# Third attention stage of a language-model tower: z ahead of the scores, third norm turned unsplit, exponentials last

## The chip, the cores and the metric

The kernel runs on one core of one Trainium2 chip. Its time is the device time of one execution in microseconds (us); a smaller time is better. Engines: TensorE (PE, matmuls; its weight loads are listed as PEld), VectorE (DVE), ScalarE (ACT), GpSimd (POOL) and SyncE (SP). Each engine works through its own instructions in the order in which they are written; they meet through semaphores alone.

## The reference, cut to what matters

A tower of two layers works on 32 sequences of 128 tokens, 192 wide, in float32. The change lies in the second layer's attention, with 16 heads:

```
h  = ...                                         # after layer 0
e  = layernorm(h)                                # the kernel's third norm
for each head: qe = e @ Wqk.T ; scores = e @ qe.T ; ak = softmax(scores)
               hk = (ak @ e) @ Wvk.T             # 12 columns a head
h  = h + concat(hk)
h  = h + ffn(layernorm(h))                       # the kernel's fourth norm
```

Matrix products run on operands that are split into a high part in a rounded float32 format (F32R) and a low part, the rest; so a product is made of several matmuls.

## The kernel before, in words

The attention stage is the function `attend`. A substep n (0 to 63, two per sequence) handles one sequence and eight of its heads (a half). The name z stands for `e @ Wqk` of a pair of sequences: each substep makes z for two sequences and four heads, two substeps make it for a half, and the scores of the next two substeps use it. Substeps are written out for a prologue and an epilogue; in between a loop runs eight of them in each turn. Every engine has a loop of its own over the same substeps, and what it does in a substep stands there in a fixed order:

- PE: scores of n into banks 0 and 1 (10 matmuls of 512 columns, L1085 to L1091); z for substep n + 2 into banks 2 to 4 (30 matmuls of 256 columns, L1101 to L1105, strips in the order 2, 0, 1); into bank 6 the transposes of the third norm (four, L1113, in two of four substeps) or of the fourth (two, L1121 and L1122, in the other two); value products of n - 1 (L1131); the transposes back of n - 2 (L1141); router and value projections now and then.
- ACT: exponentials of bank 0 (four, L1174, one a head, with row sums); high copies of z strip 2 (two, L1186 and L1187); exponentials of bank 1 (four); high copies of strips 0 and 1 (L1184); copies out of bank 6 (L1192 for the third norm, L1198 and L1199 for the fourth); copy of the head outputs (`ot`, L1203).
- DVE: negated row maxima of both score banks (two, L1220), on which the exponentials wait; the third norm (L1227, L1230) or the fourth (L1236), by turns; the residual of layer 0's experts (L1242); low parts of z strip 2 (L1254, L1256), each the bank less its high copy; the reciprocal of the row sums (L1261); low parts of strips 0 and 1 (L1250); statistics (L1265), the values times the reciprocal (L1272), copies and additions out of bank 5 (L1282, L1289, L1292), more statistics (L1297, L1302).
- POOL: variance plus epsilon and its power (L1048, L1051); the split of the third norm into high and low part (L1058, L1060); copies for the next stage (L1068, L1069).

A score bank is free for the next scores once its exponentials are done (`exped`); a z bank once its low part is subtracted (`z_out`); bank 7 of the value products once `ot` is copied (`ot_out`).

Of the kernel before, what the change touches and what calls it, by code (L numbers as in the profile page):

```python
# [17 lines left out]
P = 128  # L18
SEQS, S, D = 32, 128, 192
# [922 lines left out]
def attend(nc, k, A, ctx):  # L942
# [23 lines left out]
    e3, e3s = w.take(2, 2 * P), w.take(2, 2, 2 * P)  # L966
# [14 lines left out]
    split, t3_in, t3_out, vk_in, vk_out = (sem("d_" + n) for n in ("split", "t3_in", "t3_out", "vk_in", "vk_out"))  # L981
# [48 lines left out]
    with nc.Block() as block:  # L1030
        @block.gpsimd
        def _(pool):
# [9 lines left out]
            for g, c in substeps(pool):  # L1042
# [29 lines left out]
        def _(pe):  # L1072
            pe.wait_ge(vz_set, 2)
            for g, c in substeps(pe):
# [3 lines left out]
                if on(n):  # L1078
                    e, zz = et[:, slot], z[half]
                    for odd in range(2):  # L1080
                        o = bank[odd][:, :].rearrange("p (a b) -> p a b", a=HP)
                        high, low, b = (zz[:, i, odd, :, cols] for i in range(3))
                        wait(pe, exped[odd], n)
                        pe.wait_ge(high_out[odd], n - j + HG)
                        pe.matmul(o, e[:, AH, cols], high, start=True, stop=False)  # L1085
                        pe.matmul(o, e[:, AL, cols], high, start=False, stop=False)
                        pe.wait_ge(z_out[2], n - j + HG)
                        pe.matmul(o, e[:, BH, cols], b, start=False, stop=False)
                        pe.matmul(o, e[:, BL, cols], b, start=False, stop=False)
                        pe.wait_ge(z_out[odd], n - j + HG)  # L1090
                        pe.matmul(o, e[:, AH, cols], low, start=False, stop=True).then_inc(s_in[odd], 1)  # L1091
# [24 lines left out]
                q, r = seq_behind(g, c, 4)  # L1116
                if q is not None:
                    pe.wait_ge(ln4[4], q + 1)
                    wait(pe, t4_out, 2 * q)
                    wait(pe, t3_out, seqs_until(g, c + 4))  # L1120
                    pe.transpose(bank[6][:, 0:S], e4[:, r % 2, 0:DA], k.ident)  # L1121
                    pe.transpose(bank[6][0:DB, S:2 * S], e4[:, r % 2, DA:D], k.ident).then_inc(t4_in, 1)  # L1122

# [37 lines left out]
        def _(act):  # L1161
            act.wait_ge(ones_set, 2)
            for g, c in substeps(act):
# [24 lines left out]
                q, r = seq_ahead(g, c, 2)  # L1188
                if q is not None:
# [4 lines left out]
                q, r = seq_behind(g, c, 4)  # L1194
                if q is not None:
                    act.wait_ge(t4_in, q + 1)
                    wait(act, e4_kept, 2 * q)
                    act.copy(e4t[:, r % 2, 0, :], bank[6][:, 0:S]).then_inc(t4_out, 1)  # L1198
                    act.copy(e4t[0:DB, r % 2, 1, :], bank[6][0:DB, S:2 * S]).then_inc(t4_out, 1)  # L1199
                if on(n - 1):  # L1200
# [397 lines left out]
```

## Time and profile before

| | us |
|---|---|
| median of 3 runs | 1104.39 (1102.82 to 1110.21) |
| profiled execution | 1113.55, its span 1111.7 |
| PE busy in the span | 1004.1 (90%) |
| PEld, DVE, ACT, POOL busy | 901.4 (81%), 637.7 (57%), 580.1 (52%), 258.2 (23%) |
| first and last row maxima of the attention | 485.84, 962.49 |

The span is the time from the first to the last instruction of one profiled execution. Busy shares are of that span. A matmul's end is modelled in the profile, so a PE that is shown busy throughout can still be held at a steady distance; idle times and their releasers come from the semaphores. The attention takes up the time from 462 to 977 us, 46% of the span.

### The profile page before, as it was taken

The page shows a single profiled execution, that of the slowest core. Times are in us where ns is not written, and L with a number is a line of the kernel's source. Part 1 is how long each engine was busy: PE and PEld are TensorE (multiplying, and loading weights), DVE is VectorE, ACT ScalarE, POOL GpSimd, SP SyncE. Part 2 cuts the span into 40 slices and gives each one's busy share as a digit, 9 for nine tenths or more (in the row PEclk, how much of TensorE's full clock was granted, in tenths as well). Part 3 has the DMA queues.
Part 4 walks back from the last instruction along what each step waited for, and adds up shares of the span by engine and source line. Part 5 has one row for each costly group of instructions (what it writes and reads, how often), then busy time and mean ns, then how long its engine had stood idle before and what let it go on. Part 6 is the DMA issues. An engine that isn't in the chain of part 4 may idle for free. (4 is left out here: it accounts for less than half of the span.)

```text
span 1111.7 us, 24898 instructions
## 1 busy us (share of the span) xinstructions
PE 1004.1 (90%) x7474; PEld 901.4 (81%) x7475; DVE 637.7 (57%) x1715; ACT 580.1 (52%) x2031; POOL 258.2 (23%) x455
## 2 busy tenths in 40 slices
PE   3999998807999999499999999999999999769998
PEld 2577988706999999388888888889888888549997
DVE  3412677753211111267777777777777776566775
ACT  1322333203334443167777777777777777555662
POOL 7701244454200000245512112212222121100000
PEclk9967999958899999789999999999999999869999
DMA  5646500035111111011100000000000000000001
GB/s 137 184 146 221 172 15 25 30 101 158 34 42 39 42 39 35 25 27 39 38 1 1 0 0 0 0 0 0 0 0 0 0 1 2 1 1 26 26 28 38
DMA packets 37195, 46.55 MB, mean 42 GB/s; under 512 B 5108, under 2 KB 32974, under 8 KB 36370
## 3 DMA queue, kind: packets, MB, share of 16 engines
q1 hardware_dynamic: 26338, 32.17, 9.7%
q0 software_dynamic: 4608, 9.44, 3.0%
q10 hardware_dynamic: 6192, 4.23, 1.1%
q8 instruction: 30, 0.49, 0.2%
q14 instruction: 27, 0.22, 0.1%
HBM read 27.98 MB, written 14.75 MB: 38 GB/s over the span
## 5 line engine op out<-in xcount | busy, mean ns | idle before, releaser
L1174 ACT ACTIVATE wz_a<-bank,attend_free 128x128 f32<-128x128 f32 x512 | 181.0, 366 | 122.3 <-DVE attend_free L1220 120.7
L1101 PE MATMUL bank<-tokens_turned,wz_high_and_b 128*128 128x256 f32 x384 | 108.4, 282 | 0.7 <-ACT tokens_turned L1192 0.7
L1103 PE MATMUL bank<-tokens_turned,wz_low 128*128 128x256 f32 x384 | 108.9, 284 | 0.0
L1102 PE MATMUL bank<-tokens_turned,wz_high_and_b 128*128 128x256 f32 x384 | 108.4, 282 | 0.0
L1104 PE MATMUL bank<-tokens_turned,wz_high_and_b 128*128 128x256 f32 x384 | 108.1, 281 | 0.0
L1105 PE MATMUL bank<-tokens_turned,wz_high_and_b 128*128 128x256 f32 x384 | 107.5, 280 | 0.0
L1174 ACT ACTIVATION_READ_ACCUMULATOR wz_a<-bank,attend_free 128x1 f32 x512 | 104.2, 204 | 0.0
L877 PE MATMUL bank<-turned 128*128 128x128 f32 x468 | 93.2, 281 | 7.6 <-issue 5.5
L907 ACT ACTIVATE turned<-bank 128x384 f32<-128x384 f32 x78 | 37.3, 490 | 119.7 <-PE bank L878 119.7
L1254 DVE TENSOR_TENSOR z<-bank,z 64x512 fp32r<-64x512 f32 x64 | 43.8, 684 | 89.2 <-ACT z L1187 89.2
L1048 POOL TENSOR_TENSOR attend_free<-attend_free,keep 128x1 f32<-128x1 f32 x64 | 12.1, 190 | 350.4 <-DVE attend_free L1302 350.4
L878 PE MATMUL bank<-turned 65*128 65x128 f32 x468 | 92.6, 280 | 0.0
L1250 DVE TENSOR_TENSOR z<-bank,z 128x512 fp32r<-128x512 f32 x128 | 82.5, 686 | 13.8 <-ACT z L1184 13.6
L933 DVE COPY turned<-wide 128x768 f32 x39 | 31.3, 802 | 97.8 <-PE bank L878 93.1
L1220 DVE TENSOR_REDUCE attend_free<-bank 128x4 f32<-128x512 f32 x128 | 82.9, 675 | 3.2 <-PE bank L1091 1.3
L892 PE MATMUL bank<-wide,turned 128*128 x468 | 82.6, 326 | 0.8 <-DVE turned L939 0.8
L877 PEld LDWEIGHTS bank<-turned 128*128 128x128 f32 x468 | 74.1, 196 | 9.2 <-issue 6.2
L892 PEld LDWEIGHTS bank<-wide,turned 128*128 128x128 f32 x468 | 75.0, 190 | 1.1 <-issue 1.1
L1101 PEld LDWEIGHTS bank<-tokens_turned,wz_high_and_b 128*128 128x128 f32 x384 | 72.9, 190 | 3.6 <-ACT tokens_turned L1192 1.1
L1102 PEld LDWEIGHTS bank<-tokens_turned,wz_high_and_b 128*128 128x128 f32 x384 | 72.9, 190 | 2.6
L1104 PEld LDWEIGHTS bank<-tokens_turned,wz_high_and_b 128*128 128x128 f32 x384 | 73.3, 191 | 0.0
L878 PEld LDWEIGHTS bank<-turned 65*128 65x128 f32 x468 | 73.0, 196 | 0.0
(303 smaller groups left out, 2774.8 us busy)
## 6 DMA issues: line engine op xcount, KB each, us to landing
wide<-in_w_e SPq DMA_DIRECT2D x4, 1152.0 KB
sorted_x<-wide SPq DMA_DIRECT2D x1, 3744.0 KB, 14.2
turned<-sorted_x SPq DMA_DIRECT2D x39, 96.0 KB, 1.9
sorted_y<-turned ACTq DMA_DIRECT2D x39, 96.0 KB, 1.6
wide<-in_w_e SPq DMA_DIRECT2D x4, 768.0 KB
out<-forward_free SPq DMA_DIRECT2D x32, 96.0 KB, 1.6
keep<-rows SPq DMA_DIRECT2D x8, 378.0 KB
wz_a<-in_wz SPq DMA_DIRECT2D x1, 1632.0 KB, 7.0
```

The lines of the kernel that those rows point to most:

```text
L877: pe.matmul(o, w1a[:, m], xt[:, r, 0, :], start=True, stop=False)
L878: mm = pe.matmul(o, w1b[0:DB1, m], xt[0:DB1, r, 1, :], start=False, stop=True)
L892: mm = pe.matmul(bank[4][:, 0:D], ht[:, r, c, :], k.w2e[:, e, c, :], start=(c == 0), stop=(c == FC - 1))
L1101: pe.matmul(o, wz[:, 0, m], src[:, AH, :], start=True, stop=False)
L1102: pe.matmul(o, wz[:, 0, m], src[:, AL, :], start=False, stop=False)
L1103: pe.matmul(o, wz_low[:, m], src[:, AH, :], start=False, stop=False)
L1104: pe.matmul(o, wz[:, 1, m], src[:, BH, :], start=False, stop=False)
L1105: mm = pe.matmul(o, wz[:, 1, m], src[:, BL, :], start=False, stop=True)
L1174: ins = act.activation(probs[:, par, a, :], bank[i][:, S * p:S * (p + 1)], ACT.Exp, bias=neg[:, par, a:a + 1], accum_out=sums[:, par, a:a ...
L1220: dve.tensor_reduce(neg[:, par, HP * odd:HP * (odd + 1)], bank[odd][:, :].rearrange("p (a b) -> p a b", a=HP), X, ALU.max, negate=True).th ...
L1250: dve.tensor_tensor(zz[:, 1, i, two, :], b, zz[:, 0, i, two, :], ALU.subtract).then_inc(z_out[i], 1)
L1254: dve.tensor_tensor(zz[DB:P, 2, 0, two, :], b[0:DB], zz[0:DB, 2, 0, two, :], ALU.subtract)
```

## The change

On every engine the order within a substep changes, and the split of the third norm moves. The transposes into bank 6 come first on PE, then z, then the scores. The third norm is transposed as it is (two transposes for four); ACT copies its high part out of bank 6 with rounding, and DVE subtracts for the low part (L1222 of the changed kernel), so POOL has no split left. On ACT the copies out of bank 6 come first, then z's high copies, then `ot` (of n - 2 for n - 1), then all eight exponentials. On DVE the reciprocal and the value product of n - 1 come first, then the third norm's low part, then z's low parts with a norm between strips 0 and 1, then statistics, and the maxima of n behind them.

ACT in the second substep of the loop, where the third norm passes bank 6. CAST z are z's high copies, CAST tokens_turned and COPY what leaves banks 6 and 7, ACTIVATE the exponentials; REGISTER_ALU and ISA work on counters and waits. Before:

```order
L1174 ACTIVATE wz_a,attend_free<-bank,attend_free 128x128 x4
L1180 REGISTER_ALU
L1186 CAST z<-bank 64x512
L1187 CAST z<-bank 64x512
L1174 ACTIVATE wz_a,attend_free<-bank,attend_free 128x128 x4
L1184 CAST z<-bank 128x512 x2
L1190 REGISTER_ALU
L1192 CAST tokens_turned<-bank 128x4x128
L1203 COPY attend_free<-bank 128x256
```

ACT in the same substep of the change:

```order
L1158 REGISTER_ALU
L1160 CAST tokens_turned<-bank 128x2x128
L1171 REGISTER_ALU
L1177 CAST z<-bank 64x512
L1178 CAST z<-bank 64x512
L1175 CAST z<-bank 128x512 x2
L1182 COPY attend_free<-bank 128x256
L1190 ACTIVATE wz_a,attend_free<-bank,attend_free 128x128 x8
```

The exponentials, in two groups of four with z's strip 2 between them, became one group of eight at the end; the copy out of bank 6 moved from behind z to its front and is half as wide.

DVE in the same substep, from the maxima on (TENSOR_REDUCE), with z's low parts as TENSOR_TENSOR z and the norm as TENSOR_SCALAR. Before:

```order
L1220 TENSOR_REDUCE attend_free<-bank 128x4 x2
L1236 TENSOR_SCALAR attend_free<-keep,attend_free 128x192
L1253 ISA
L1254 TENSOR_TENSOR z<-bank,z 64x512
L1256 TENSOR_TENSOR z<-bank,z 64x512
L1261 RECIPROCAL attend_free<-attend_free 128x8
L1250 TENSOR_TENSOR z<-bank,z 128x512 x2
L1272 TENSOR_TENSOR attend_free<-wz_a,attend_free 128x8x12
L1289 ISA
L1289 TENSOR_TENSOR keep<-keep,bank 128x2x4x12
L1297 ISA
L1297 BN_STATS attend_free<-keep 128x6
```

DVE in the same substep of the change:

```order
L1209 RECIPROCAL attend_free<-attend_free 128x8
L61 REGISTER_ALU
L1215 TENSOR_TENSOR attend_free<-wz_a,attend_free 128x8x12
L1222 TENSOR_TENSOR tokens_turned<-bank,tokens_turned 128x2x128
L1241 ISA
L1242 TENSOR_TENSOR z<-bank,z 64x512
L1244 TENSOR_TENSOR z<-bank,z 64x512
L1238 TENSOR_TENSOR z<-bank,z 128x512
L1259 TENSOR_SCALAR attend_free<-keep,attend_free 128x192
L1238 TENSOR_TENSOR z<-bank,z 128x512
L1267 REGISTER_ALU
L1268 TENSOR_REDUCE attend_free<-bank 128x4 x2
```

The maxima moved from ahead of z's low parts to behind them, the norm from ahead of them to between the last two; reciprocal and value product stand first and belong to the substep before.

The diff, cut to its core (scores, value product and the norms are moved without another change):

```diff
@@ -963,7 +963,7 @@
-    e3, e3s = w.take(2, 2 * P), w.take(2, 2, 2 * P)
+    e3 = w.take(2, 2 * P)
...
-    split, t3_in, t3_out, vk_in, vk_out = (sem("d_" + n) for n in ("split", "t3_in", "t3_out", "vk_in", "vk_out"))
+    t3_in, t3_high, t3_out, vk_in, vk_out = (sem("d_" + n) for n in ("t3_in", "t3_high", "t3_out", "vk_in", "vk_out"))
...
-                q, r = seq_ahead(g, c, 1)
-                if q is not None:
-                    pool.wait_ge(ln3[4], q + 1)
-                    wait(pool, t3_in, q - 1)
-                    pool.sem_inc(k.paced)
-                    pool.tensor_copy(e3s[:, r % 2, 0, :].bitcast(F32R), e3[:, r % 2, :]).then_inc(split, 1)
-                    pool.wait_ge(split, 2 * q + 1)
-                    pool.tensor_tensor(e3s[:, r % 2, 1, :], e3[:, r % 2, :], e3s[:, r % 2, 0, :], ALU.subtract
-                                       ).then_inc(split, 1)
...
+                q, r = seq_ahead(g, c, 2)
+                if q is not None:
+                    pe.wait_ge(ln3[4], q + 1)
+                    wait(pe, t3_out, q)
+                    wait(pe, t4_out, 2 * seqs_until(g, c - 6))
+                    for i in range(2):
+                        mm = pe.transpose(bank[6][:, S * i:S * (i + 1)], e3[:, r % 2, P * i:P * (i + 1)], k.ident)
+                    mm.then_inc(t3_in, 1)
+                q, r = seq_behind(g, c, 4)
+                if q is not None:
+                    pe.wait_ge(ln4[4], q + 1)
+                    wait(pe, t4_out, 2 * q)
+                    wait(pe, t3_out, seqs_until(g, c + 4))
+                    pe.transpose(bank[6][:, 0:S], e4[:, r % 2, 0:DA], k.ident)
+                    pe.transpose(bank[6][0:DB, S:2 * S], e4[:, r % 2, DA:D], k.ident).then_inc(t4_in, 1)
                 if on(n, -HG, N - HG):
...
-                q, r = seq_ahead(g, c, 2)
-                if q is not None:
-                    pe.wait_ge(split, 2 * q + 2)
-                    wait(pe, t3_out, q)
-                    wait(pe, t4_out, 2 * seqs_until(g, c - 6))
-                    for i in range(4):
-                        mm = pe.transpose(bank[6][:, S * i:S * (i + 1)],
-                                          e3s[:, r % 2, i // 2, P * (i % 2):P * (i % 2) + P], k.ident)
-                    mm.then_inc(t3_in, 1)
...
+                if on(n):
+                    e, zz = et[:, slot], z[half]
+                    for odd in range(2):
+                        o = bank[odd][:, :].rearrange("p (a b) -> p a b", a=HP)
...
+                        pe.matmul(o, e[:, AH, cols], low, start=False, stop=True).then_inc(s_in[odd], 1)
...
-                for i in (0, 2, 1, 3, 4):
-                    if i in (0, 1):
-                        if on(n):
-                            act.wait_ge(maxed[i], n + 1)
-                            wait(act, pv_in, n - 1)
-                            for p in range(HP):
-                                a = HP * i + p
-                                ins = act.activation(probs[:, par, a, :], bank[i][:, S * p:S * (p + 1)], ACT.Exp,
-                                                     bias=neg[:, par, a:a + 1], accum_out=sums[:, par, a:a + 1])
-                            ins.then_inc(exped[i], 1)
-                    elif on(n, -HG, N - HG):
-                        i = {2: 2, 3: 0, 4: 1}[i]
+                q, r = seq_ahead(g, c, 2)
+                if q is not None:
+                    act.wait_ge(t3_in, q + 1)
+                    wait(act, s_in[1], n - j)
+                    act.copy(et[:, r // HG, AH:BH + 1, S * j:S * (j + 1)],
+                             bank[6][:, 0:2 * S].rearrange("p (a b) -> p a b", a=2)).then_inc(t3_high, 1)
+                q, r = seq_behind(g, c, 4)
+                if q is not None:
+                    act.wait_ge(t4_in, q + 1)
+                    wait(act, e4_kept, 2 * q)
+                    act.copy(e4t[:, r % 2, 0, :], bank[6][:, 0:S]).then_inc(t4_out, 1)
+                    act.copy(e4t[0:DB, r % 2, 1, :], bank[6][0:DB, S:2 * S]).then_inc(t4_out, 1)
+                for i in (2, 0, 1):
+                    if on(n, -HG, N - HG):
                         zz, two = z[1 - half], slice(2 * j, 2 * j + 2)
                         act.wait_ge(z_in[i], n + HG + 1)
                         wait(act, s_in[1], n - j)
@@ -1185,23 +1176,20 @@
                         else:
                             act.copy(zz[0:DB, 2, 0, two, :], b[0:DB]).then_inc(high_out[i], 1)
                             act.copy(zz[DB:P, 2, 1, two, :], b[DB:P]).then_inc(high_out[i], 1)
...
-                    act.wait_ge(t3_in, q + 1)
-                    wait(act, s_in[1], n - j)
-                    act.copy(et[:, r // HG, :, S * j:S * (j + 1)],
-                             bank[6][:, :].rearrange("p (a b) -> p a b", a=4)).then_inc(t3_out, 1)
...
+                if on(n - 2):
+                    act.wait_ge(pv_in, n - 1)
+                    wait(act, back_in, n - 3)
+                    act.copy(ot[:, par, :, :], bank[7][:, 0:2 * P].rearrange("p (a b) -> p a b", a=2)
                              ).then_inc(ot_out, 1)
+                if on(n):
+                    for i in range(2):
+                        act.wait_ge(maxed[i], n + 1)
+                        wait(act, pv_in, n - 1)
+                        for p in range(HP):
+                            a = HP * i + p
+                            ins = act.activation(probs[:, par, a, :], bank[i][:, S * p:S * (p + 1)], ACT.Exp,
+                                                 bias=neg[:, par, a:a + 1], accum_out=sums[:, par, a:a + 1])
+                        ins.then_inc(exped[i], 1)
...
-                if on(n):
+                if on(n - 1):
+                    was = c - 1
                     for odd in range(2):
-                        dve.wait_ge(s_in[odd], n + 1)
-                        dve.tensor_reduce(neg[:, par, HP * odd:HP * (odd + 1)],
-                                          bank[odd][:, :].rearrange("p (a b) -> p a b", a=HP),
-                                          X, ALU.max, negate=True).then_inc(maxed[odd], 1)
...
+                        dve.wait_ge(exped[odd], n)
+                    dve.reciprocal(rec[:, 1 - par, :], sums[:, 1 - par, :]).then_inc(recip, 1)
+                    dve.wait_ge(recip, n)
+                    wait(dve, vk_out, 4 * g + HG * (was // 4) + was % HG + 1)
+                    wait(dve, pv_in, n - 2)
...
+                    dve.tensor_tensor(vz[:, 1 - par, :, 0:HO].rearrange("p (a b) o -> p a b o", a=2),
+                                      v.rearrange("p (b a o) -> p a b o", a=2, b=HP),
+                                      rec[:, 1 - par, :].rearrange("p (a b) -> p a b", a=2).unsqueeze(3).to_broadcast(
+                                          [P, 2, HP, HO]), ALU.mult).then_inc(vz_out, 1)
+                q, r = seq_ahead(g, c, 2)
                 if q is not None:
+                    dve.wait_ge(t3_high, q + 1)
+                    dve.tensor_tensor(et[:, r // HG, AL:BL + 1, S * j:S * (j + 1)],
+                                      bank[6][:, 0:2 * S].rearrange("p (a b) -> p a b", a=2),
+                                      et[:, r // HG, AH:BH + 1, S * j:S * (j + 1)], ALU.subtract
+                                      ).then_inc(t3_out, 1)
...
+                    q, r = seq_ahead(g, c, 1)
+                    if i == 0 and q is not None:
+                        dve.wait_ge(ln3[3], q + 1)
+                        wait(dve, t3_in, q - 1)
...
+                    q, r = seq_behind(g, c, 3)
+                    if i == 0 and q is not None:
+                        dve.wait_ge(ln4[3], q + 1)
+                        wait(dve, t4_in, q - 1)
...
                 if qa is not None:
                     dve.wait_ge(hy, qa + 1)
                     dve.sem_inc(k.paced)
                     dve.bn_stats(st[:, 0, ra, :], H[:, qa, :]).then_inc(ln3[0], 1)
                 if on(n):
+                    for odd in range(2):
+                        dve.wait_ge(s_in[odd], n + 1)
+                        dve.tensor_reduce(neg[:, par, HP * odd:HP * (odd + 1)],
+                                          bank[odd][:, :].rearrange("p (a b) -> p a b", a=HP),
+                                          X, ALU.max, negate=True).then_inc(maxed[odd], 1)
```

## Rows read from the trace of the kernel before

**Rows 1.** Busy by stretch: PE PEld DVE ACT POOL, granted clock, DMA share, GB/s.

```profile
600.00:700.00 100.00, 100.00 (x861) 89.15 (x860) 75.28 (x186) 74.38 (x300) 20.36 (x54) 1.00 0.00 0
```

**Rows 2.** Waits 600 to 900 us: engine, line, releaser: total us, times, longest.

```profile
ACT wz_a L1174 <- DVE attend_free L1220: 76.4, 40, 2.0
DVE z L1254 <- ACT z L1187: 50.2, 39, 1.8
...
PEld bank L1085 <- ACT z L1184: 0.3, 2, 0.2
DVE attend_free L1220 <- PE bank L1091: 0.2, 1, 0.2
```

**Rows 3.** DVE in time: start, us, line, operation, count, [idle before].

```profile
705.96 1.38 DVE L1220 TENSOR_REDUCE attend_free<-bank 128x4 f32<-128x512 f32 x2
707.25 0.91 DVE L1236 TENSOR_SCALAR attend_free<-keep,attend_free 128x192 f32 x1
709.28 0.68 DVE L1254 TENSOR_TENSOR z<-bank,z 64x512 fp32r<-64x512 f32 x1 [1.12 <-ACT z L1187]
709.98 0.69 DVE L1256 TENSOR_TENSOR z<-bank,z 64x512 fp32r<-64x512 f32 x1
710.88 0.20 DVE L1261 RECIPROCAL attend_free<-attend_free 128x8 f32<-128x8 f32 x1 [0.21 <-ACT wz_a L1174]
711.29 1.29 DVE L1250 TENSOR_TENSOR z<-bank,z 128x512 fp32r<-128x512 f32 x2 [0.21 <-ACT z L1184]
712.49 0.25 DVE L1272 TENSOR_TENSOR attend_free<-wz_a,attend_free 128x96 f32<-128x96 f32 x1
...
714.84 0.37 DVE L1236 TENSOR_SCALAR attend_free<-keep,attend_free 128x192 f32 x1
715.13 0.41 DVE L1242 SCALAR_TENSOR_TENSOR keep<-turned,keep  x1
...
720.17 0.35 DVE L1265 BATCH_NORM_STATS2 attend_free<-keep 128x6 f32 x1
720.44 0.24 DVE L1272 TENSOR_TENSOR attend_free<-wz_a,attend_free 128x96 f32<-128x96 f32 x1
...
722.29 0.39 DVE L1227 TENSOR_SCALAR attend_free<-keep,attend_free 128x192 f32 x1
722.60 0.30 DVE L1230 TENSOR_SCALAR attend_free<-keep,attend_free 128x64 f32 x1
722.82 0.40 DVE L1242 SCALAR_TENSOR_TENSOR keep<-turned,keep  x1
...
736.51 1.29 DVE L1220 TENSOR_REDUCE attend_free<-bank 128x4 f32<-128x512 f32 x2
```

**Rows 4.** ACT in time, the same stretch.

```profile
706.68 0.37 ACT L1174 ACTIVATE wz_a<-bank,attend_free 128x128 f32<-128x128 f32 x1 [1.94 <-DVE attend_free L1220]
...
708.07 0.57 ACT L1186 CAST z<-bank 64x512 fp32r<-64x512 f32 x1
...
709.27 0.37 ACT L1174 ACTIVATE wz_a<-bank,attend_free 128x128 f32<-128x128 f32 x1
...
712.08 0.42 ACT L1203 COPY attend_free<-bank 128x256 f32<-128x256 f32 x1
...
719.28 0.31 ACT L1198 COPY attend_free<-bank 128x128 f32<-128x128 f32 x1
...
719.59 0.39 ACT L1203 COPY attend_free<-bank 128x256 f32<-128x256 f32 x1
```

**Rows 5.** POOL in time, second instruction of the split.

```profile
707.32 0.73 POOL L1060 TENSOR_TENSOR attend_free<-attend_free 128x256 f32<-128x256 f32 x1
```

**Rows 6.** Weight loads in time, four transposes of the third norm.

```profile
709.87 0.46 PEld L1113 LDWEIGHTS bank<-keep,attend_free 128*128 128x128 f32 x4
```

**Rows 7.** Busy by stretch, columns of rows 1: an earlier stage, the attention's end.

```profile
160.00:180.00 20.00, 17.55 (x123) 15.77 (x122) 14.55 (x62) 6.53 (x29) 9.68 (x15) 1.00 0.08 25
955.00:961.00 6.00, 5.07 (x35) 3.49 (x35) 3.62 (x9) 3.68 (x20) 0.73 (x2) 1.00 0.01 3
```

More of the change, by code:

```diff
@@ L1077, in _ @@
                 cols = slice(S * j, S * (j + 1))
-                if on(n):
[L1079 to L1091, printed above, removed]
+                q, r = seq_ahead(g, c, 2)
[13 more added lines that the diff above has]
+                    pe.transpose(bank[6][0:DB, S:2 * S], e4[:, r % 2, DA:D], k.ident).then_inc(t4_in, 1)
                 if on(n, -HG, N - HG):
@@ L1106, in _ @@
                         mm.then_inc(z_in[i], 1)
-                q, r = seq_ahead(g, c, 2)
-                if q is not None:
-                    pe.wait_ge(split, 2 * q + 2)
-                    wait(pe, t3_out, q)
-                    wait(pe, t4_out, 2 * seqs_until(g, c - 6))
-                    for i in range(4):
-                        mm = pe.transpose(bank[6][:, S * i:S * (i + 1)],
-                                          e3s[:, r % 2, i // 2, P * (i % 2):P * (i % 2) + P], k.ident)
-                    mm.then_inc(t3_in, 1)
[L1116 to L1122, printed above, removed]
+                if on(n):
+                    e, zz = et[:, slot], z[half]
+                    for odd in range(2):
+                        o = bank[odd][:, :].rearrange("p (a b) -> p a b", a=HP)
+                        high, low, b = (zz[:, i, odd, :, cols] for i in range(3))
+                        wait(pe, exped[odd], n)
+                        pe.wait_ge(high_out[odd], n - j + HG)
+                        pe.matmul(o, e[:, AH, cols], high, start=True, stop=False)
+                        pe.matmul(o, e[:, AL, cols], high, start=False, stop=False)
+                        pe.wait_ge(z_out[2], n - j + HG)
+                        pe.matmul(o, e[:, BH, cols], b, start=False, stop=False)
+                        pe.matmul(o, e[:, BL, cols], b, start=False, stop=False)
+                        pe.wait_ge(z_out[odd], n - j + HG)
+                        pe.matmul(o, e[:, AH, cols], low, start=False, stop=True).then_inc(s_in[odd], 1)
                 if on(n - 1):
@@ L1187, in _ @@
                             act.copy(zz[DB:P, 2, 1, two, :], b[DB:P]).then_inc(high_out[i], 1)
-                q, r = seq_ahead(g, c, 2)
-                if q is not None:
-                    act.wait_ge(t3_in, q + 1)
-                    wait(act, s_in[1], n - j)
-                    act.copy(et[:, r // HG, :, S * j:S * (j + 1)],
-                             bank[6][:, :].rearrange("p (a b) -> p a b", a=4)).then_inc(t3_out, 1)
[L1194 to L1200, printed above, removed]
-                    act.wait_ge(pv_in, n)
-                    wait(act, back_in, n - 2)
-                    act.copy(ot[:, 1 - par, :, :], bank[7][:, 0:2 * P].rearrange("p (a b) -> p a b", a=2)
-                             ).then_inc(ot_out, 1)
+                if on(n - 2):
+                    act.wait_ge(pv_in, n - 1)
+                    wait(act, back_in, n - 3)
+                    act.copy(ot[:, par, :, :], bank[7][:, 0:2 * P].rearrange("p (a b) -> p a b", a=2)
+                             ).then_inc(ot_out, 1)
+                if on(n):
[7 more added lines that the diff above has]
+                        ins.then_inc(exped[i], 1)
         @block.vector
@@ L1224, in _ @@
-                if q is not None:
-                    dve.wait_ge(ln3[3], q + 1)
-                    wait(dve, split, 2 * q - 2)
-                    dve.tensor_scalar(e3[:, r % 2, 0:D], H[:, q, :], mv[:, 0, r, 0:1], rs[:, 0, r, :],
-                                      ALU.subtract, ALU.mult)
-                    dve.tensor_scalar(e3[:, r % 2, D:2 * P], H[:, q, DA:D], mv[:, 0, r, 0:1], rs[:, 0, r, :],
-                                      ALU.subtract, ALU.mult).then_inc(ln3[4], 1)
-                q, r = seq_behind(g, c, 3)
@@ L1233, in _ @@
-                if q is not None:
-                    dve.wait_ge(ln4[3], q + 1)
-                    wait(dve, t4_in, q - 1)
-                    dve.tensor_scalar(e4[:, r % 2, :], H[:, q, :], mv[:, 1, r, 0:1], rs[:, 1, r, :],
-                                      ALU.subtract, ALU.mult).then_inc(ln4[4], 1)
+                        dve.wait_ge(exped[odd], n)
+                    dve.reciprocal(rec[:, 1 - par, :], sums[:, 1 - par, :]).then_inc(recip, 1)
+                    dve.wait_ge(recip, n)
@@ L1257, in _ @@
                                               ALU.subtract).then_inc(z_out[i], 1)
-                    if i == 2 and on(n):
-                        for odd in range(2):
-                            dve.wait_ge(exped[odd], n + 1)
-                        dve.reciprocal(rec[:, par, :], sums[:, par, :]).then_inc(recip, 1)
+                    q, r = seq_ahead(g, c, 1)
+                    if i == 0 and q is not None:
+                        dve.wait_ge(ln3[3], q + 1)
+                        wait(dve, t3_in, q - 1)
+                        dve.tensor_scalar(e3[:, r % 2, 0:D], H[:, q, :], mv[:, 0, r, 0:1], rs[:, 0, r, :],
+                                          ALU.subtract, ALU.mult)
+                        dve.tensor_scalar(e3[:, r % 2, D:2 * P], H[:, q, DA:D], mv[:, 0, r, 0:1], rs[:, 0, r, :],
+                                          ALU.subtract, ALU.mult).then_inc(ln3[4], 1)
+                    q, r = seq_behind(g, c, 3)
+                    if i == 0 and q is not None:
+                        dve.wait_ge(ln4[3], q + 1)
+                        wait(dve, t4_in, q - 1)
+                        dve.tensor_scalar(e4[:, r % 2, :], H[:, q, :], mv[:, 1, r, 0:1], rs[:, 1, r, :],
+                                          ALU.subtract, ALU.mult).then_inc(ln4[4], 1)
                 if qa is not None:
```

13 lines of the change are left out of this document (2 added, 11 removed).

## The prediction

> **What bounds the kernel now.** I read the busy times by stretch first, then the list of waits, then the instructions of VectorE (DVE) and ScalarE (ACT) in order of time. Only the attention stage is touched, and its steady part looks the same from 500 to 900 us. In the stretch 600 to 700 TensorE (PE) is shown busy for the whole 100 us at a granted clock of 1.00, with weight loads on 89.15, DVE at 75.28 and ACT at 74.38 [rows 1]. Read alone, this says that PE is the limit and the other two have a quarter to spare.
>
> The waits tell more [rows 2]. PE waited 0.3 us in 300 us, so nobody holds it up. But DVE's maxima waited for PE's scores only 0.2 us in 39 substeps, so PE holds nobody up either. What DVE and ACT wait for is each other: ACT's exponentials wait for DVE's maxima (76.4 us in 40 waits, 1.9 us each), and DVE's first low part of z waits for ACT's high copy (50.2 us in 39 waits, 1.3 us each). These two waits close a ring. In substep n DVE takes the maxima, ACT makes exponentials and high copies of z, DVE subtracts z's low parts and does its small work, and only then takes the next maxima. That ring has no PE in it, and four of its turns take 736.51 - 705.96 = 30.55 us, 7.64 us a substep [rows 3]. PE needs the same time for its own work. So there are two limits of equal length, and an idle quarter of DVE or ACT is no slack: it is the time in which each waits for the other.
>
> Inside one turn the two engines work side by side twice. From 709.28 DVE subtracts the low part of strip 2 (0.70 + 0.69 us [rows 3]) while from 709.27 ACT runs the second four exponentials (1.39 us, as the first four: 708.07 - 706.68 [rows 4]). And from 712.49 DVE does the value product, residual and statistics, up to the next maxima; here it is ACT that waits.
>
> **The change, part by part.** In the new ACT order all eight exponentials of substep n come last, and behind them, in substep n+1, the copies out of bank 6 and then the high copies of z. In the new DVE order the maxima of n+1 come last, behind all low parts of z of n+1, which need those high copies. So the ring becomes: maxima n, eight exponentials n, bank 6 copy, high copy of strip 2, low parts 2, 0 and 1 with a norm among them, maxima n+1. Every piece now follows the one before. The first overlap above is gone. The second changes sides: reciprocal, value product, residual and statistics move beside the exponentials, out of the ring.
>
> The pieces, as distances from start to start:
> - maxima to first exponential: 706.68 - 705.96 = 0.72 [rows 3, 4]
> - eight exponentials: 2 x 1.39 = 2.78 [rows 4]
> - bank 6 copies: 719.59 - 719.28 = 0.31 for the two 128-column copies of the fourth norm [rows 4]. The third norm's 256-column high copy is not in the trace; below it stands half of that pair (0.16), above it a 256-column copy's whole busy time, 0.42 [rows 4]. I take 0.31, the same columns.
> - high copies of strip 2 until DVE starts on it: 709.28 - 708.07 = 1.21 [rows 3, 4]
> - low parts: 0.70 + 0.69 for strip 2, then 712.49 - 711.29 = 1.20 for the other two [rows 3]
>
> Together 7.61 us. Among the low parts stands a norm, which used to lie in DVE's wait and cost nothing there: the third in its two instructions 722.82 - 722.29 = 0.53, or the fourth, 715.13 - 714.84 = 0.29 [rows 3]. In two of four substeps bn_stats follows before the maxima, 720.44 - 720.17 = 0.27 [rows 3]. The four kinds of substep are then 7.61 + 0.53 = 8.14, 7.61 + 0.29 = 7.90, 7.61 + 0.29 + 0.27 = 8.17 and 7.61 + 0.53 + 0.27 = 8.41; together 32.62 against 30.55 now, 2.07 more in four, 0.52 more in each.
>
> The other edits. PE loses two of four transposes per sequence: 0.46 / 4 = 0.115 us each [rows 6], 0.23 in two substeps, so PE needs 7.64 - 0.12 = 7.52 a substep, under the ring's 8.16: off the path, worth nothing, and PE will idle some 0.6 us a substep. z ahead of the scores lets PE fill the time until the exponentials free the score banks; that is cover for PE, which then isn't the limit. GpSimd (POOL) loses the split. That takes its contention from the norms, which with the split beside it stood 0.91 us instead of 0.37 [rows 3, 5], and some 0.7 us (its second instruction, 0.73 [rows 5]) from the one chain ahead of the first scores. DVE gains a 256-column subtraction for the third norm's low half, between 0.35 (bn_stats, the nearest short row) and 0.68 us (the same with 512 columns) [rows 3]. It and the reciprocal and value product of n lie between the last exponential and the second high copy. They end 0.22 + 0.41 + 0.25 + 0.35 to 0.68 = 1.23 to 1.56 after that exponential (the reciprocal starts at 710.88 against 709.27 + 1.39, the next instruction at 711.29, the product takes 0.25 [rows 3, 4]), and z's low part is due at 0.31 + 1.21 = 1.52. Covered, then; at the upper end it would show with 0.04 us. The transposes now stand first on PE, with z and scores queued behind them, and wait for a norm that DVE makes a substep earlier. That norm ends one low part (0.60) or more before DVE's maxima, and PE comes to it only behind the value product and turned-back outputs of that substep; ACT's copy of it comes after the exponentials, 3.5 us (0.72 + 2.78) behind the maxima. Both are in time. The copy of the head outputs (ot) moves behind z's high copies, in ACT's wait for the maxima. PE's value product waits for it, with PE idle there anyway.
>
> **Sum.** The ring closes 61 times (substep 0's z has no exponentials ahead of it, the last two substeps have no z): 61 x 0.52 = 31.7, less 0.7 at the start: +31 us. z of substep 0 now delays the first scores, and the last substep without z comes one turn sooner; I count these as equal. The profiled execution took 1113.55 us, so it would take 1144.6. It lies 9.2 us above the median of the runs, 1104.39; from the median the forecast is **1135 us**, 2.8% slower.
>
> **Rivals.**
> A. PE sets the pace after all, and the change ends faster. That needs the ring to be shorter than PE's 7.52 us, which my sum misses by 0.64; exponentials that start on half of the maxima are in it already. For it speaks that PE is busy 100% [rows 1]; against it, that DVE never waits for PE [rows 2]. It decides wherever ACT or DVE pass their pieces on faster by 8% than the rows. Price: 32 sequences x 0.23 = 7.4 us less, 1097. Perfetto Trace Analysis (Identifying the Most-Contended Engine) in the Trainium skill says to work first on the engine of highest occupancy, TensorE judged by its weight loads; here that names PE, 89 against 75, and the removed transposes would be the part that counts, 1097 instead of 1135. The waits of this trace do not bear that out. Chance 0.10.
> B. With idle time in every substep the granted clock falls and PE becomes the limit again. At 1.2 instead of 2.4 GHz its 7.52 us would be at most 15.0; in a quarter of the substeps that is 15 x 6.9 = 104 more, 1240. Against it: a stretch of 20 us with 17.55 of them busy kept 1.00, and so did the end of the attention with 5.07 of 6.00 [rows 7]. The new share would be 7.52 / 8.16, 92%. TensorE: Matmul & The Clock Gate (A second HAM failure mode) in the Trainium skill tells of a kernel whose short idles between groups of matmuls made the clock swing between its levels; the stretches just named show idles of that kind without it. Chance 0.03.
> C. The norms, now in the ring, stay at their contended length (0.91 for 0.37 [rows 3]): +0.54 a substep, 61 x 0.54 = 33 more, 1168. With the split gone little of POOL is left near them. Chance 0.06.
>
> **How the numbers follow.** The ring case has 0.81. Its own range comes from its unknown pieces: the bank 6 copy (-0.15 to +0.11 in half of the substeps, -5 to +3 us), the subtraction (+0.04 in half, +1), and 0.05 us at each of three handovers in either direction (9 us): 1121 to 1148. Widened to part of C above and towards A below, the range is **1114 to 1160**, with A, B and most of C outside. A measurement of this kernel tells 1% (11 us) from no change. Slower by over 1% are the ring case but for its extreme, B and C: 0.86. A ends inside 1% mostly: same 0.09, faster 0.05.
>
> **What would show it.** Right: the distance between maxima (L1268) of 8.1 to 8.2 us on average, in a pattern of four with the shortest where the fourth norm stands without bn_stats; DVE's wait before the first low part (L1242) falling from 1.3 to a few tenths; ACT's wait for the maxima growing from 1.9 by the ring's 0.5 to 2.4 us; PE idle about 0.6 us a substep, ahead of the value product (L1120) or the scores; norms at 0.3 to 0.4 us. Wrong: maxima that wait for PE's scores (L1112), a distance under 7.7, or a clock under 1.00 between 500 and 900 us.

## The result: slower by 3.0%

The changed kernel takes 1140.24 us (median of 4 runs, 1132.31 to 1146.45) against 1107.3 (1102.82 to 1116.42) for the kernel before: a ratio of 1.030, 95% interval 1.024 to 1.036. The forecast was 1135, 2.8% slower.

The profiled execution of the changed kernel took 1132.31 us with a span of 1129.7, only 18 us more than the span before. That is less than the medians differ by, and the stages say why. From the first residual of the attention to its last router copy went 513.85 us before and 542.01 after, 28.2 more; but the attention began at 453.47 us in this execution and at 462.34 in the other. The stages ahead of it are not touched by the change; their PE clock was granted at 0.86 in the first 100 us before and at 0.97 here. A single execution of this kernel thus carries some 10 us from elsewhere. Inside the attention the distances between maxima repeat far better: in the changed kernel each of the four kinds of substep repeats within 0.02 us from substep 9 to 57.

Busy by stretch (PE, PEld, DVE, ACT, POOL, granted clock, DMA share, GB/s) of the changed kernel, to be held against [rows 1]:

```profile
0.00:100.00 100.00, 77.03 (x403) 58.60 (x405) 36.08 (x144) 26.26 (x111) 46.30 (x64) 0.97 0.60 184
600.00:700.00 100.00, 93.31 (x794) 81.55 (x793) 72.06 (x180) 68.80 (x281) 12.12 (x38) 1.00 0.00 0
```

In the attention every engine is less busy than before, PE by 6.7 points, at an unchanged clock of 1.00. The waits of 600 to 900 us (engine, line, releaser: us in total, times, longest), against [rows 2]:

```profile
ACT wz_a L1190 <- DVE attend_free L1268: 93.9, 37, 2.8
DVE attend_free L1209 <- ACT wz_a L1190: 61.1, 37, 1.9
PEld bank L1120 <- issue: 31.9, 32, 1.1
PE bank L1120 <- ACT attend_free L1182: 20.3, 37, 0.7
DVE z L1242 <- ACT z L1178: 12.7, 37, 0.4
...
PEld bank L1120 <- ACT attend_free L1182: 3.2, 5, 0.7
```

ACT's wait for the maxima grew from 1.9 to 93.9 / 37 = 2.5 us; DVE's wait for the high copy (L1242) fell from 1.3 to 0.34, and a new one of 1.65 for the exponentials stands ahead of the reciprocal (L1209), which now lies outside the ring. PE, which had waited for another engine 0.3 us in all, waits ahead of the value product (L1120) for the copy of the head outputs. In these 300 us no maximum waits for PE's scores.

One turn of the ring, DVE first, then ACT (start, us, line, operation, [idle before]), as in [rows 3] and [rows 4]:

```profile
705.55 1.28 DVE L1268 TENSOR_REDUCE attend_free<-bank 128x4 f32<-128x512 f32 x2
...
709.28 0.20 DVE L1209 RECIPROCAL attend_free<-attend_free 128x8 f32<-128x8 f32 x1 [1.44 <-ACT wz_a L1190]
709.52 0.26 DVE L1215 TENSOR_TENSOR attend_free<-wz_a,attend_free 128x96 f32<-128x96 f32 x1
709.70 0.42 DVE L1222 TENSOR_TENSOR tokens_turned<-bank,tokens_turned 128x256 fp32r<-128x256 f32 x1
710.53 0.69 DVE L1242 TENSOR_TENSOR z<-bank,z 64x512 fp32r<-64x512 f32 x1 [0.41 <-ACT z L1178]
711.23 0.69 DVE L1244 TENSOR_TENSOR z<-bank,z 64x512 fp32r<-64x512 f32 x1
711.95 0.69 DVE L1238 TENSOR_TENSOR z<-bank,z 128x512 fp32r<-128x512 f32 x1
712.56 0.37 DVE L1259 TENSOR_SCALAR attend_free<-keep,attend_free 128x192 f32 x1
712.85 0.68 DVE L1238 TENSOR_TENSOR z<-bank,z 128x512 fp32r<-128x512 f32 x1
713.45 0.68 DVE L1268 TENSOR_REDUCE attend_free<-bank 128x4 f32<-128x512 f32 x1
```

```profile
706.27 0.37 ACT L1190 ACTIVATE wz_a<-bank,attend_free 128x128 f32<-128x128 f32 x1 [2.51 <-DVE attend_free L1268]
...
709.03 0.41 ACT L1160 CAST tokens_turned<-bank 128x256 fp32r<-128x256 f32 x1
709.28 0.61 ACT L1177 CAST z<-bank 64x512 fp32r<-64x512 f32 x1
709.91 0.58 ACT L1178 CAST z<-bank 64x512 fp32r<-64x512 f32 x1
710.52 1.07 ACT L1175 CAST z<-bank 128x512 fp32r<-128x512 f32 x2
711.48 0.39 ACT L1182 COPY attend_free<-bank 128x256 f32<-128x256 f32 x1
714.16 0.37 ACT L1190 ACTIVATE wz_a<-bank,attend_free 128x128 f32<-128x128 f32 x1 [2.29 <-DVE attend_free L1268]
```

From 705.55 to 713.45 everything happens one after the other: maxima; exponentials from 706.27; bank 6 copy at 709.03; high copy of strip 2 from 709.28; its low part from 710.53; strip 0, the fourth norm, strip 1; maxima. The value product and the third norm's low half are done at 710.12, 0.41 us before the low part is due. This turn, with the fourth norm and no bn_stats (DVE's statistics for a coming norm), takes 7.90 us, the shortest of the four kinds.

### The profile page after: what moved, and what is told of

The parts are those of the page before. It is cut to its first block and busy times, and to the rows that moved or that the text cites. A ratio compares the mean times of both kernels' runs of the same rounds, so it can differ in the third digit from the quotient of the medians.

```text
span 1129.7 us, 24680 instructions
## 1 busy us (share of the span) xinstructions
PE 991.6 (88%) x7410; PEld 883.8 (78%) x7411; DVE 646.4 (57%) x1747; ACT 574.5 (51%) x2031; POOL 222.6 (20%) x391
## 5 line engine op out<-in xcount | busy, mean ns | idle before, releaser
L1093 PE MATMUL bank<-tokens_turned,wz_high_and_b 128*128 128x256 f32 x384 | 113.5, 296 | 0.9 <-DVE tokens_turned L1222 0.9
L1190 ACT ACTIVATION_READ_ACCUMULATOR wz_a<-bank,attend_free 128x1 f32 x512 | 111.0, 217 | 0.0
L1097 PE MATMUL bank<-tokens_turned,wz_high_and_b 128*128 128x256 f32 x384 | 108.6, 283 | 0.0
L1096 PE MATMUL bank<-tokens_turned,wz_high_and_b 128*128 128x256 f32 x384 | 108.5, 283 | 0.0
L1094 PE MATMUL bank<-tokens_turned,wz_high_and_b 128*128 128x256 f32 x384 | 108.4, 282 | 0.0
L1238 DVE TENSOR_TENSOR z<-bank,z 128x512 fp32r<-128x512 f32 x128 | 87.6, 687 | 3.0 <-ACT z L1175 1.0
L1209 DVE RECIPROCAL attend_free<-attend_free 128x8 f32<-128x8 f32 x64 | 13.0, 203 | 106.4 <-ACT wz_a L1190 106.4
## 6 DMA issues: line engine op xcount, KB each, us to landing
sorted_x<-wide SPq DMA_DIRECT2D x1, 3744.0 KB, 14.2
```

Of the source, the lines that this page charges most:

```text
L1093: pe.matmul(o, wz[:, 0, m], src[:, AH, :], start=True, stop=False)
L1094: pe.matmul(o, wz[:, 0, m], src[:, AL, :], start=False, stop=False)
L1096: pe.matmul(o, wz[:, 1, m], src[:, BH, :], start=False, stop=False)
L1097: mm = pe.matmul(o, wz[:, 1, m], src[:, BL, :], start=False, stop=True)
L1238: dve.tensor_tensor(zz[:, 1, i, two, :], b, zz[:, 0, i, two, :], ALU.subtract).then_inc(z_out[i], 1)
```

## The experiments

Each was run beside the kernel before on the same chip; the distance between maxima is the mean of substeps 9 to 57 in the trace (48 distances; 7.63 before, 8.16 after), and "attention" the time from its first residual to its last router copy. Ratios are formed from runs side by side, so they can differ a little from the quotient of two medians.

| | median, us | ratio to before (95%) | distance, us | attention, us |
|---|---|---|---|---|
| changed kernel | 1140.2 | 1.030 (1.024 to 1.036) | 8.16 | 542.0 |
| e1 norms ahead | 1118.1 | 1.011 (1.003 to 1.019) | 7.85 | 523.0 |
| e2 ot copy ahead | 1149.9 | 1.040 (1.033 to 1.048) | 8.42 | 558.4 |
| e3 maxima early | 1101.9 | 0.995 (0.990 to 0.999) | 7.59 | 507.8 |
| e4 maxima early, norms ahead | 1095.3 | 0.987 (0.982 to 0.992) | 7.48 | 498.9 |
| e5 unsplit turn alone | 1117.3 | 1.012 (1.007 to 1.017) | 7.78 | 519.1 |
| e6 scores first | 1356.2, one run | | 11.84 | 763.9 |
| e7 as e4, fewer waits | 1089.6 | 0.989 (0.985 to 0.993) | 7.48 | 501.1 |

The theory: the ring of DVE and ACT, made serial by the new orders, sets the pace. The rivals: PE's new wait for the head outputs, the unsplit transposes, or z ahead of the scores.

**e1, norms out of the ring.** In the DVE loop of the changed kernel:

```diff
+                q, r = seq_ahead(g, c, 1)
+                if q is not None:
+                    dve.wait_ge(ln3[3], q + 1)
...
+                q, r = seq_behind(g, c, 3)
+                if q is not None:
+                    dve.wait_ge(ln4[3], q + 1)
...
                 for i in (2, 0, 1):
...
-                    q, r = seq_ahead(g, c, 1)
-                    if i == 0 and q is not None:
...
-                    q, r = seq_behind(g, c, 3)
-                    if i == 0 and q is not None:
...
```

Expected: 

> The changed kernel with one edit on DVE: the third or fourth norm stands ahead of z's low parts again, no longer between the last two. Ring theory (maxima, eight exponentials, bank 6 copy, high copy, low parts, maxima set the pace): per round of four substeps the ring loses 0.51 + 0.29 + 0.29 + 0.51 = 1.60 us of norms; DVE's wait ahead of the first low part, 0.35 to 0.41 us, takes them in but for 0.10 and 0.14 at the two third norms. So 0.34 less a substep, distance between maxima 8.16 -> 7.82, 61 x 0.34 = 21 us less than the changed kernel: about 1119, ratio to the kernel before 1.011. Rival (PE's wait for the copy of the head outputs sets the pace): the norm is on nobody's way to that copy, distance stays 8.16, ratio 1.030.

Measured: distance 7.85, 1118.1 us. The four kinds of substep lost 0.27, 0.30, 0.34 and 0.31 us, 0.30 on average where 0.34 was expected. The fourth norm, 0.29 us long, gave back its full length (0.27 and 0.30). The third, 0.51 us long, gave back 0.34 and 0.31: DVE's wait of 0.35 to 0.41 us, into which it moved, is no longer than that, and the rest still stands in the ring.

**e2, PE's wait taken away.** In the ACT loop of the changed kernel the block of the ot copy (`if on(n - 2)`) stands ahead of `for i in (2, 0, 1)`.

```diff
+                if on(n - 2):
+                    act.wait_ge(pv_in, n - 1)
+                    wait(act, back_in, n - 3)
+                    act.copy(ot[:, par, :, :], bank[7][:, 0:2 * P].rearrange("p (a b) -> p a b", a=2)
+                             ).then_inc(ot_out, 1)
                 for i in (2, 0, 1):
...
-                if on(n - 2):
...
```

Expected: 

> The changed kernel with one edit on ACT: the copy of the head outputs (ot) stands ahead of z's high copies, so PE's value product, whose wait for that copy heads PE's list of waits, finds it done. Ring theory: the copy now lies inside the ring and adds its 0.27 to 0.39 us a substep: distance 8.16 -> 8.43 to 8.55, 61 times that is 16 to 24 us more, 1156 to 1164, ratio 1.045 to 1.052, and PE idles elsewhere. Rival (PE's wait sets the pace): PE's 0.6 us of idle time a substep goes, distance 7.5, about 37 us less, 1103, ratio 0.997.

Measured: distance 8.42, 0.26 more, as the ring wants, by just about the copy's 0.27; the attention grew by 16.4 us. The median, 1149.9 us, is 9.6 us above that of the changed kernel and under the expected 1156 to 1164, and the intervals of the two ratios overlap a little; the distance decides here. The rival's 7.5 is out. The waits of PE in 600 to 900 us:

```profile
PE bank L1082 <- DVE attend_free L1259: 14.4, 18, 1.0
PEld bank L1120 <- issue: 12.8, 36, 0.4
PE bank L1075 <- DVE attend_free L1253: 12.7, 18, 1.0
```

The wait for the head outputs is gone, and PE idles more elsewhere, ahead of the transposes (L1075, L1082), which wait for the norms: 14.4 + 12.7 = 27.1 us against the changed kernel's 20.3. The longest wait of the busiest engine was not what set the pace.

**e3 and e4, maxima earlier.** In the DVE loop of the changed kernel (e4 also has the edit of e1, and `i == 2`):

```diff
                 for i in (2, 0, 1):
...
+                    if i == 0 and on(n):
+                        for odd in range(2):
+                            dve.wait_ge(s_in[odd], n + 1)
+                            dve.tensor_reduce(neg[:, par, HP * odd:HP * (odd + 1)],
...
...
-                if on(n):
-                    for odd in range(2):
...
```

Expected of e3: 

> The changed kernel with one edit on DVE: the maxima stand between z's low parts 0 and 1, ahead of norm, last low part and bn_stats. Ring theory: the ring loses 0.60 + 0.41 + 0.13 us on average and is 7.02, under PE's own time. PE then sets the pace, and maxima wait for scores. If PE's own time is the 7.52 us of the prediction: distance 7.52, 61 x 0.64 = 39 less than the changed kernel, 1101, ratio 0.994. If PE has less to do than it seemed, the distance is between 7.02 and 7.52 and the ratio down to 0.967. Rival (what costs is something else in the change: the unsplit transposes, z ahead of the scores): distance near 8.16, ratio 1.03.

Expected of e4: 

> The changed kernel with two edits on DVE: norms ahead of z's low parts, as in e1_norm_ahead, and maxima right behind the low part of strip 2, ahead of strips 0 and 1. Ring theory: the ring is 0.72 + 2.78 + 0.27 + 1.23 + 1.42 = 6.4 us plus 0.1 for third norms, far under PE's time, so the distance between maxima is PE's own time a substep, and the run measures it: 7.52 by the prediction, ratio 0.994, maxima waiting for PE's scores in every substep. A smaller distance, down to 7.0, would say that PE was not a second limit of equal length before the change. Rival (PE's waits within the new order hold it up whatever DVE does): distance 7.8 or more.

Measured: e3 7.59 and 1101.9 us, e4 7.48 and 1095.3 us. The waits of e4:

```profile
ACT wz_a L1190 <- DVE attend_free L1264: 41.3, 41, 1.0
DVE attend_free L1264 <- PE bank L1112: 38.0, 72, 0.9
ACT z L1175 <- PE bank L1097: 19.4, 40, 0.6
PEld bank L1120 <- issue: 14.6, 41, 0.4
```

Now the maxima wait for PE's scores (38.0 us) and ACT's high copies for PE's z, which neither kernel shows; PE waits for no other engine any more. So 7.48 is PE's own time with two transposes fewer, where the prediction had put 7.52. In e3 PE waits for a norm that stands behind the maxima (weight load L1082, 3.7 us in 300): from its value product to its first matmul of z it takes 1.60 us a substep against 1.47 in e4, all of it in the substeps with the fourth norm, which makes its 7.59. The same transposes, the same z ahead of the scores: what the change lost lay in the place of maxima and norms on DVE. e4 is 1.3% (0.8 to 1.8%) faster than the kernel before and beats both.

**e5, the unsplit turn alone**, in the kernel before: POOL's split removed, two transposes, high copy on ACT, and on DVE

```diff
+                q, r = seq_ahead(g, c, 2)
+                if q is not None:
+                    dve.wait_ge(t3_high, q + 1)
+                    dve.tensor_tensor(et[:, r // HG, AL:BL + 1, S * j:S * (j + 1)],
+                                      bank[6][:, 0:2 * S].rearrange("p (a b) -> p a b", a=2),
+                                      et[:, r // HG, AH:BH + 1, S * j:S * (j + 1)], ALU.subtract
+                                      ).then_inc(t3_out, 1)
                 wait(dve, back_in, min(n - 1, N) if isinstance(n, int) else n - 1)
```

Expected: 

> The kernel before with one part of the change alone: the third norm turned unsplit (two transposes, ACT copies the high part, DVE subtracts for the low part behind the value product, POOL has no split); every other order as before. Theory of two limits of equal length (DVE and ACT's ring 7.6, PE 7.6): PE gains 0.12 a substep, but the subtraction (0.28 from its start to the next in the changed kernel's trace, up to its 0.42) lies in the old ring in two of four substeps, so where the third norm passes the distance grows by 0.1 to 0.4 and elsewhere it can't shrink: 7.65 to 7.8 on average, ratio 1.001 to 1.01. Rival (PE alone was the limit before): distance 7.51, 7 us less, ratio 0.993.

Measured: 7.78 and 1117.3 us, 1.2% slower than the kernel before. The four kinds of substep went from 7.79, 7.75, 7.45, 7.54 to 8.08, 8.06, 7.45, 7.54: only those with a third norm grew, by 0.30, though these are the ones in which PE has two transposes fewer. DVE there:

```profile
704.74 0.25 DVE L1262 TENSOR_TENSOR attend_free<-wz_a,attend_free 128x96 f32<-128x96 f32 x1
704.90 0.42 DVE L1270 TENSOR_TENSOR tokens_turned<-bank,tokens_turned 128x256 fp32r<-128x256 f32 x1
705.24 0.25 DVE L1286 TENSOR_TENSOR keep<-keep,bank 128x96 f32 x1
...
706.24 1.26 DVE L1210 TENSOR_REDUCE attend_free<-bank 128x4 f32<-128x512 f32 x2
```

The subtraction holds DVE for 0.34 us (704.90 to 705.24) inside the old ring. PE's smaller work bought nothing: PE, busy for 97.01 us of the stretch 600 to 700, now waits ahead of its scores for ACT's copies of z (9.7 us in 300). The addition to DVE shows nearly in full, so the old ring was a limit of its own too.

**e6, z's cover taken away.** In the PE loop of the changed kernel the block of the scores stands ahead of z again.

```diff
+                if on(n):
+                    e, zz = et[:, slot], z[half]
...
                 if on(n, -HG, N - HG):
                     src = et[:, (slot + half) % 2]
...
-                if on(n):
-                    e, zz = et[:, slot], z[half]
...
```

Expected: 

> The changed kernel with one edit on PE: the scores stand ahead of z again, everything else as changed. The prediction called z ahead of the scores mere cover for PE, worth nothing. Ring theory with that cover gone: the scores of a substep wait for the exponentials of the one before, z comes behind them, and ACT's high copies wait for z. From the maxima: 0.72 + 2.78 + 0.1 to the second bank's release, scores 1.14, z strip 2 10 x 0.117 + 0.28, then the pieces as before: 1.23 + 1.42 + 1.20 + norm and statistics 0.54, together 10.4 to 10.6 a substep in place of 8.16, 61 times 2.3 or 140 us more, some 1280. Taken literally as worth nothing: 8.16, 1140.

Measured: 11.84 us and 1356.2 us in one run, 76 us above the expectation. PE now stands in the ring: ACT's first high copy waits for PE's z, and PE's scores wait for ACT's exponentials. Waits of 700 to 900 us:

```profile
ACT z L1177 <- PE bank L1111: 62.8, 17, 4.8
PE bank L1091 <- ACT wz_a L1190: 27.3, 17, 1.9
```

Beyond the expected 10.5 something else came in. PE in time:

```profile
700.09 0.49 PE L1091 MATMUL bank<-z,tokens_turned 128*128 128x512 f32 x1 [1.37 <-ACT wz_a L1190]
...
700.64 0.51 PE L1094 MATMUL bank<-z,tokens_turned 128*128 128x512 f32 x1
700.95 0.63 PE L1095 MATMUL bank<-z,tokens_turned 128*128 128x512 f32 x1
701.38 0.63 PE L1097 MATMUL bank<-z,tokens_turned 128*128 128x512 f32 x1
...
703.94 0.40 PE L1107 MATMUL bank<-tokens_turned,wz_high_and_b 128*128 128x256 f32 x1
...
704.29 0.28 PE L1109 MATMUL bank<-tokens_turned,wz_low 128*128 128x256 f32 x1
...
708.82 0.64 PE L1120 MATMUL bank<-wz_a,attend_free 128*32 128x128 f32 x16 [1.04 <-ACT attend_free L1182]
...
712.07 0.79 PE L1091 MATMUL bank<-z,tokens_turned 128*128 128x512 f32 x1 [1.62 <-ACT wz_a L1190]
```

And the stretch 700 to 800 us of e6, with the columns of the first table of stretches above:

```profile
700.00:800.00 100.00, 78.68 (x530) 65.97 (x531) 47.88 (x119) 47.85 (x189) 8.72 (x27) 0.85 0.00 0
```

After an idle of 1.37 us the first scores start 0.23 to 0.32 us apart, from 700.95 on 0.43, which is 512 columns at 1.2 GHz; z is back at 0.12 (256 columns from 704.29 on), less than half of that for half the columns. So PE ran some three microseconds at the lower level. The granted clock of 0.85 over these 100 us says the same: (1 - 0.85) / 0.5 = 30 us at half speed, 3.6 a substep on average.

The lower level did not come in every substep, and so the same run shows its price. Two stretches of four substeps each, one of every kind, from maxima to maxima:

```profile
607.30:650.03 42.73, 32.06 (x260) 26.71 (x259) 23.54 (x59) 23.12 (x90) 3.87 (x12) 1.00 0.01 1
650.03:697.74 47.71, 37.11 (x261) 31.23 (x260) 23.54 (x59) 23.12 (x90) 3.87 (x12) 0.86 0.00 0
```

DVE and ACT are busy equally long in both, and PE's idle times are alike (0.95 to 1.04 us ahead of the value product, 1.37 to 1.90 ahead of the scores); what differs is the clock. At 1.00 a substep takes 42.73 / 4 = 10.68 us, close to the expected 10.4 to 10.6: that is the ring with PE in it. At 0.86 it takes 47.71 / 4 = 11.93, so the clock costs 1.25 us a substep there.

**e7, fewer waits on PE.** In e4 the two waits for `exped` ahead of the value product are left out.

```diff
                     pe.wait_ge(vz_out, n)
-                    for odd in range(2):
-                        pe.wait_ge(exped[odd], n)
                     wait(pe, ot_out, n - 1)
```

Expected: 

> e4_max_early_norm_ahead, in which PE is the limit, with two waits less on PE: ahead of the value product it no longer waits for both groups of exponentials, since the value times the reciprocal, for which it waits as well, was made from both. If the gap shown there as issue (0.36 us a substep in e4) is the price of several waits in a row: up to 0.2 less a substep, distance 7.48 -> 7.3, 61 times that is 11 us less than e4, about 1084, ratio 0.977. If the gap belongs to the first wait or to the change of operand: no change, 1095, ratio 0.987.

Measured: the same distance to the hundredth, 7.48, and 1089.6 us with an interval that overlaps that of e4. The gap of PE's weight loads ahead of the value product is 14.2 us in 40 (14.6 in 41 in e4). Waits that are long fulfilled cost nothing here: in e4 the exponentials of n - 1 end some 5 us before the value product starts (707.3 and 712.76).

## Why the prediction held, and which terms were off

- Two limits of equal length before: held. e4 gives PE's own time without the two transposes as 7.48, so 7.48 + 0.12 = 7.60 with them, against 7.63 measured; and e5 shows the ring as a limit, since an operation put into it shows nearly in full (0.30 of 0.34 us).
- The new ring: 8.14, 7.90, 8.17 and 8.41 were forecast, 8.11, 7.89, 8.21 and 8.43 measured. Two pieces were a little off and cancel: the third norm's high copy takes 0.25 from start to start (709.03 to 709.28), not 0.31, and the two instructions of strip 2 stand 1.42 ahead of the next (710.53 to 711.95), not 1.39, with 1.25 in place of 1.21 ahead of them.
- Norms without contention: 0.37 us at 712.56, as forecast; rival C is out. Its price was too high in any case: in the kernel before, from substep 9 to 57, 24 of 48 norms ran beside the split, and only 11 of these took 0.77 to 0.93 us, the other 13 took 0.37. The subtraction of the low half was covered, with 0.41 us left where the bounds allowed 0.29 to -0.04.
- PE off the path, idle 0.6 us a substep: 6.7% of 8.16 is 0.55, ahead of the value product, as named. That z ahead of the scores is "cover for PE" named the mechanism but no size: with the rest of the new orders it is what keeps PE out of the ring, worth 10.68 - 8.16 = 2.5 us a substep at a clock of 1.00, and 11.84 - 8.16 = 3.7 with what the clock took in e6.
- The sum: +31 forecast, +28.2 in the attention of the profiled executions, +33 in the medians, 1135 against 1140. Two terms were too large, the turns by 1.3 us and the start and end by 1.5. Over the 61 closed turns the growth was 30.4, not 31.7. Start and end took away 2.2, not 0.7: I counted the z of substep 0 and the substep without z as equal, with 0.7 for the split. In fact the last turn but one, which has no z ahead of its maxima any more, took 4.81 instead of 7.66; the first maxima came 1.3 later after the first residual (24.78 against 23.51); and the first transposes came 3.05 after that residual instead of 6.18. Together 30.4 - 2.9 + 1.3 and 0.6 less behind the last maxima make the 28.2. The medians say +33 and the span +18; single executions differ by some 10 us in the stages ahead, which these runs do not split further. So the mechanism held, but that the total came within 5 us of the median is in part luck.
- Rival A, PE sets the pace after all: not here, but e3 and e4 are that case, reached by taking work out of the ring. By the Trainium skill's Perfetto Trace Analysis (Identifying the Most-Contended Engine), PE was the engine to relieve, with weight loads on 89.15 of 100 us; e5 took two transposes a sequence from PE, put a subtraction of 0.34 us on DVE, and was 1.2% slower. The measurement decides: with a ring of the same length beside it, the busiest engine is not enough to go by.
- Rival B, the clock: 1.00 in the changed kernel between 500 and 900 us, so not here. In e6, with PE idle about 1.0 and 1.4 to 1.9 us in a substep, it went between its two levels and cost 1.25 us a substep at 0.86. The Trainium skill's TensorE: Matmul & The Clock Gate (A second HAM failure mode) tells of such a swing where short idles stand between groups of matmuls. e6 agrees, with 0.86 over four substeps, though the four before them kept 1.00 with the same idles.

## What to carry to other kernels

When an engine is busy all the time and the others wait only for each other, look for a ring among those others: add up its pieces from start to start, and check the sum against the distance between two equal instructions before trusting it. In such a ring an instruction costs nearly its full length where it stands between a releaser and the one who waits, and a few lines away in a wait only what the wait cannot take in (e1); so place work by that, and place the releasing instruction (here the maxima) as early as its own inputs allow. A wait at the head of the busiest engine's list can be a mere effect: e2 removed it, and the substep got 0.26 us longer.

## What the runs showed of the hardware

The norm's instruction over 192 columns on DVE took 0.37 us in every substep from 9 to 57 of the changed kernel, which has no split on POOL. In the kernel before, 24 of the 48 norms of the same substeps ran beside the split, and it mattered which came first. In 11 POOL's subtraction (L1060) began before the norm or at most 0.08 us behind it: the norm took 0.77 to 0.93 us. In 13 it began 0.12 us or more behind: the norm took 0.37, and POOL's subtraction 0.77 to 0.85 instead of 0.73 to 0.75. In 3 of the 13 the third norm's second instruction (L1230) followed, and that one took 0.73 instead of 0.30.

PE's clock kept 1.00 with one idle of about half a microsecond a substep. In e6, with idles of about 1.0 and 1.4 to 1.9 us in each, it kept 1.00 over one stretch of four substeps and was 0.86 over the next; in the turn shown it had fallen 0.9 us after PE had started again, behind an idle of 1.37 us. Two waits on semaphores that were fulfilled some 5 us before cost PE no measurable time (e7).
